# Expert feed-forward stage: POOL waits for a tile's addition one tile later, and the first-layer biases of all experts are loaded once

## Chip, cores and metric

One core of one Trainium2 chip. The metric is the device time of one execution in microseconds; the kernel before has a median of 1200.88 us in 3 runs (1197.31 to 1201.28).

## The reference, cut to what matters

The input `x` has 8 x 256 tokens of width 256. A gated MLP with 2 of 8 experts per batch entry feeds a linear attention; a projection with low-rank terms follows; and then a shared MLP and a mixture of 12 experts, of which each token uses 2. Only that last mixture is touched. In the reference it is dense:

```python
def _geglu(h):
    a, g = jnp.split(h, 2, axis=-1)
    return a * jax.nn.gelu(g, approximate=False)
...
logits = (xf @ Wr + br) / TAU
top_val, top_idx = jax.lax.top_k(logits, 2)
top_w = jax.nn.softmax(top_val, axis=-1)
...
h = jnp.einsum('nd,edh->enh', xf, We1) + be1[:, None, :]
yE = jnp.einsum('enh,ehd->end', _geglu(h), We2) + be2[:, None, :]
yr = jnp.einsum('end,ne->nd', yE, w)
```

`be1` is the first-layer bias (12 x 1536), `We1` 256 x 1536 and `We2` 768 x 256 per expert, all fp32.

## The kernel before

The earlier stages leave, in DRAM, the output with the shared part in it (`out`), and the tokens sorted by expert in slots of 256 (`x_slots`), each row with its weight and its row number in `out`. A table `tile_e` in SBUF says which expert each of NT = 27 tiles of 256 slots belongs to.

`stage_experts` runs the 27 tiles. Each tile is cut into NP = 3 pairs; pair q (j = q mod 3 within the tile) is one slice of 256 hidden columns: gate and up weights (two pieces of 128x512) and down weights (a third piece). One pair's three pieces come from DRAM as one row per partition with four bias values at its end (`ffn_w`, CHUNK + B1 wide), into one of RING = 6 buffers `w_raw`. For fp32 accuracy every operand is split in a high part (fp32r) and a remainder, and each product is three matmuls.

What each engine does in a pair q; every engine's order is written by hand, and the engines meet only through counting semaphores:
- **SyncE** loads, a tile at a time: `x_raw` (after `meta_ok`: POOL has taken the weights and rows out of the buffer two tiles back), then three `w_raw` (after `wd_lo_ok`: POOL has done the remainder of the slot six back).
- **TensorE**: `gate_up(q+1)` (24 matmuls of 256 columns), then `down(q)` (12 matmuls); after the first pair of a tile, `turn`: four transposes of the next tile's x (L1755). `down` waits for `wd_lo_ok` and `h_lo_ok`.
- **ScalarE**: gelu of the gate (L1670), after `g_ok` and after `wd_lo_ok`, since POOL has copied the biases in the same step; the high part of `hid` (L1679); the high parts of the weights of pair q+3 (L1659).
- **VectorE**: `hid` = (a + bias) x gelu (L1726), `h_lo` (L1730), the remainders of gate and up weights of pair q+3 (L1701); at j = 0 it copies the tile before out of PSUM into `yo` (L1717), after `yo_free`.
- **POOL**: the remainder of the down weights of pair q+3 (L1611) and the copy of four bias values (L1613); at j = 0 the output bias times the row weight (L1593) and the load of the next output bias (L1569); at j = 1 two indirect DMAs that add `yo` of the tile before to `out` at the rows in `row` (L1603); at j = 2 first the wait until these have landed (`added`), then the remainder, then `yo_free` and the copies of weights and rows of the next tile (L1580, L1581), which raise `meta_ok`.

The loop is peeled: tile 0, then a hardware loop over two tiles (6 pairs) per iteration, then two tiles.

Of the kernel before, what the change touches and what calls it, by code (L numbers as in the profile page):

```python
# [84 lines left out]
class Chip:  # L85


    def __init__(self, ins, out):
        self.xT = ins["xT"]
        self.cond_8 = ins["cond_8"]  # L90
        self.cond_w = ins["cond_w"]
        self.ffn_w = ins["ffn_w"]
        self.shared_w = ins["shared_w"]
        self.attn_w = ins["attn_w"]
        self.vec = ins["vec"]
        self.rows = ins["rows"]
        self.router = ins["router"]
        self.lora_w = ins["lora_w"]
        self.be2 = ins["be2"]
        self.consts = ins["consts"]  # L100
        self.out = out
# [1355 lines left out]
def stage_experts(nc, k):  # L1457


    with ExitStack() as ctx:  # L1460
# [6 lines left out]
        def sem(name):  # L1467
            return ctx.enter_context(nc.semaphore("e_" + name))
# [4 lines left out]
        STEPS = NT // 2  # L1473
        U = ES // P
        assert NT == 2 * STEPS + 1
        w_raw = [sb(f"w_raw{i}", [P, CHUNK + B1]) for i in range(RING)]
        w_hi = sb("w_hi", [P, RING, CHUNK], F32R)
        w_lo = sb("w_lo", [P, RING, CHUNK], F32R)
        ident = k.head_sb[:, C_ID:C_ID + P]
        b1 = sb("b1", [P, RING, B1])  # L1480
        b2 = [sb(f"b2_{i}", [P, D]) for i in range(2)]
        x_raw = [sb(f"x_raw{i}", [P, U, S_N]) for i in range(2)]
        wgt = [sb(f"wgt{i}", [P, U]) for i in range(2)]
        row = [sb(f"row{i}", [P, U], U32) for i in range(2)]
        b2w = [sb(f"b2w{i}", [P, U, D]) for i in range(2)]
        x_hi = [sb(f"x_hi{i}", [P, C, ES], F32R) for i in range(2)]
        x_lo = [sb(f"x_lo{i}", [P, C, ES], F32R) for i in range(2)]
# [8 lines left out]
        ps_t = ps("ps_t", [P, C, ES])  # L1496

        raw_in = [sem(f"raw_in{i}") for i in range(RING)]
        b_in = [sem(f"b_in{i}") for i in range(2)]
        x_in = [sem(f"x_in{i}") for i in range(2)]  # L1500
        w_hi_ok = sem("w_hi_ok")
# [3 lines left out]
        x_hi_ok = sem("x_hi_ok")  # L1505
        x_lo_ok = sem("x_lo_ok")
        meta_ok = sem("meta_ok")
        g_ok = sem("g_ok")
        a_ok = sem("a_ok")
        gelu_ok = sem("gelu_ok")  # L1510
# [28 lines left out]
        @block.sync  # L1539
        def _(sp):  # L1540
            def tile(it, half):
                t = it * 2 + half
                tt = span(t, 1)
                e = sp.value_load(k.tile_e[0:1, tt], min_val=0, max_val=E - 1)

                sp.wait_ge(meta_ok, t + 1)
                sp.dma_start(x_raw[half][:, :, :], x_v[:, tt, :, :].rearrange("p o u d -> p (o u) d")
                             ).then_inc(x_in[half], 16)
                for j in range(NP):
                    n = half * NP + j  # L1550

                    sp.wait_ge(wd_lo_ok, it * RING + n + 1)
                    sp.dma_start(w_raw[n][:, :], k.ffn_w[ds(e, 1), j].rearrange("e p n -> (e p) n")
                                 ).then_inc(raw_in[n], 16)

            with sp.Fori(0, STEPS) as it:
                for half in range(2):
                    tile(it, half)
            tile(STEPS, 0)

        @block.gpsimd
        def _(pool):
# [31 lines left out]
                ins.then_inc(b2w_ok, 1)  # L1594

            def may_add(it, half):
                pool.wait_ge(yo_ok, it * 2 + half + 3)

            def add(it, half):

                b = half % 2
                for u in range(U):
                    pool.indirect_dma_start(out=k.out, out_offset=bass.IndirectOffsetOnAxis(ap=row[b][:, u:u + 1], axis=0),  # L1603
                                            in_=yo[b][:, u, :], in_offset=None, compute_op=ALU.add).then_inc(added, 16)

            def down_tails(n, it):
                slot, cols = n % RING, slice(2 * PIECE, 3 * PIECE)
                pool.wait_ge(w_hi_ok, it * (3 * NQ) + 3 * n + 3)

                pool.wait_ge(w_lo_ok, it * (2 * NQ) + 2 * (n + 1))  # L1610
                pool.tensor_tensor(w_lo[:, slot, cols], w_raw[slot][:, cols], w_hi[:, slot, cols].bitcast(F32),  # L1611
                                   ALU.subtract)
                pool.tensor_copy(b1[:, slot, :], w_raw[slot][:, CHUNK:CHUNK + B1]).then_inc(wd_lo_ok, 1)  # L1613

            def pair(it, q):
                half, j = divmod(q, NP)

                if j == 0:
                    may_weight(it, half)
                if j == 1 and not is_first(it, q):  # L1620
                    may_add(it, half - 1)
                if j == 2 and not is_first(it, q):

                    pool.wait_ge(added, it * 64 + half * 32)
                if j == 2 and not is_last(it, q):
                    may_take(it, half + 1)
                if not is_last(it, q):
                    down_tails(q + NP, it)
                if j == 0:
                    weighted_bias(it, half)  # L1630
                    if not is_last(it, q):
                        if not is_first(it, q):

                            pool.wait_ge(b2w_ok, it * 2 + half)
                        bias(it, half + 1)
                if j == 1 and not is_first(it, q):
                    add(it, half - 1)
                if j == 2 and not is_first(it, q):
                    pool.sem_inc(yo_free, 1)
                if j == 2 and not is_last(it, q):  # L1640
                    take(it, half + 1)

# [2 lines left out]
            take(0, 0)  # L1645
            for n in range(NP):
                down_tails(n, 0)
            peeled(pool, pair)
            may_add(STEPS, 0)
            add(STEPS, 0)  # L1650
            pool.wait_ge(added, NT * 32)

        @block.scalar
        def _(act):
            def weight_heads(slot, landed, pieces=range(3)):
                act.wait_ge(raw_in[slot], landed)
                for i in pieces:
                    cols = slice(i * PIECE, (i + 1) * PIECE)
                    act.activation(w_hi[:, slot, cols], w_raw[slot][:, cols], ACT.Copy).then_inc(w_hi_ok, 1)  # L1659

            def x_heads(it, half):
                act.wait_ge(t_ok, it * 2 + half + 3)
                act.activation(x_hi[half % 2][:, :, :], ps_t[:, :, :], ACT.Copy).then_inc(x_hi_ok, 1)

            def pair(it, q):
                half, j = divmod(q, NP)
                act.wait_ge(g_ok, it * NQ + q + 1)
                act.wait_ge(wd_lo_ok, it * NQ + q + 1 + RING)
                for i in range(2):
                    act.activation(g_act[q % 2][:, i, :], ps_g[q % 2][:, i, :], ACT.Gelu,  # L1670
                                   bias=b1[:, q % RING, 2 + i:3 + i]).then_inc(gelu_ok, 1)
                if not is_last(it, q):
                    n = q + NP

                    weight_heads(n % RING, it * 16 + 16 * (1 + n // RING), (0,))
                act.wait_ge(down_ok, it * NQ + q + 1)
                for i in range(2):
                    act.wait_ge(hid_ok, it * (2 * NQ) + 2 * q + i + 5)
                    act.activation(h_hi[q % 2][:, i, :], hid[q % 2][:, i, :], ACT.Copy).then_inc(h_hi_ok, 1)  # L1679
                if not is_last(it, q):  # L1680
                    if j == 1:
                        x_heads(it, half + 1)
                    weight_heads(n % RING, it * 16 + 16 * (1 + n // RING), (1, 2))

            x_heads(0, 0)
            for n in range(NP):
                weight_heads(n, 16)
            peeled(act, pair)

        @block.vector  # L1690
        def _(dve):
            dve.sem_inc(x_lo_ok, 1)
            dve.sem_inc(hid_ok, 4)
            dve.sem_inc(yo_ok, 2)
# [25 lines left out]

            def pair(it, q):
                half, j = divmod(q, NP)
                dve.wait_ge(a_ok, it * NQ + q + 1)
                for i in range(2):
                    dve.wait_ge(gelu_ok, it * (2 * NQ) + 2 * q + i + 1)
                    dve.scalar_tensor_tensor(hid[q % 2][:, i, :], ps_a[q % 2][:, i, :], b1[:, q % RING, i:i + 1],  # L1726
                                             g_act[q % 2][:, i, :], ALU.add, ALU.mult).then_inc(hid_ok, 1)
                for i in range(2):
                    dve.wait_ge(h_hi_ok, it * (2 * NQ) + 2 * q + i + 1)
# [9 lines left out]
            x_tails(0, 0)  # L1739
            for n in range(NP):  # L1740
                weight_tails(n, 0)
            peeled(dve, pair)
            copy_out(STEPS, 0)

# [129 lines left out]
def packed(**i):  # L1874
# [4 lines left out]
    def mlp(gate, up, down, pairs):  # L1879
        out = []  # L1880
        for j in range(pairs):
# [14 lines left out]
        "xT": halves(f["x"].reshape(T, D).T),  # L1896
        "cond_8": f["cond_8"],
        "cond_w": np.stack(cond),
        "ffn_w": np.concatenate([ffn, be1.reshape(E, 2, FFN_PAIRS, PAIR // P, P).transpose(0, 2, 4, 1, 3).reshape(
            E, FFN_PAIRS, P, B1)], axis=3),  # L1900
        "shared_w": mlp(f["L0_ffn_Ws1"][:, :HS], f["L0_ffn_Ws1"][:, HS:], f["L0_ffn_Ws2"], HS // PAIR),
        "attn_w": cat(halves(f["L0_attn_in_proj_weight"].T), halves(f["L0_attn_out_w"].T),
                      halves(f["L0_cond2_W_base"].T), halves(f["L0_cond2_As"].reshape(P, D).T), bs),
# [23 lines left out]
```

## Time and profile before

| | |
|---|---|
| median of 3 runs | 1200.88 us |
| span of the profiled execution | 1198.8 us |
| TensorE matmul busy | 1073.8 us (90%) |
| VectorE busy | 800.2 us (67%) |
| ScalarE busy | 670.0 us (56%) |
| POOL busy | 496.1 us (41%) |
| expert stage, from its first load to the end | 779.8 to 1198.8 us |

The profile is one execution. A busy share is over the whole span, so a stage is read from stretches of its own. In the list of instructions the bracket behind one is the idle time of its engine before it, and what ended it by the trace. Where an instruction waits for several semaphores the trace names the one whose producer came last by its records, which isn't always the one that mattered. "PEld" is TensorE's weight load, "POOLq" POOL's sequencer, "SPq" SyncE's.

### The profile page before, as it was taken

The page shows a single profiled execution, that of the slowest core. Times are in us where ns is not written, and L with a number is a line of the kernel's source. Part 1 is how long each engine was busy: PE and PEld are TensorE (multiplying, and loading weights), DVE is VectorE, ACT ScalarE, POOL GpSimd, SP SyncE. Part 2 cuts the span into 40 slices and gives each one's busy share as a digit, 9 for nine tenths or more (in the row PEclk, how much of TensorE's full clock was granted, in tenths as well). Part 3 has the DMA queues.
Part 4 walks back from the last instruction along what each step waited for, and adds up shares of the span by engine and source line. Part 5 has one row for each costly group of instructions (what it writes and reads, how often), then busy time and mean ns, then how long its engine had stood idle before and what let it go on. Part 6 is the DMA issues. An engine that isn't in the chain of part 4 may idle for free. (4 is left out here: it accounts for less than half of the span.)

```text
span 1198.8 us, 24662 instructions
## 1 busy us (share of the span) xinstructions
PE 1073.8 (90%) x8390; PEld 1020.4 (85%) x8390; DVE 800.2 (67%) x1449; ACT 670.0 (56%) x1360; POOL 496.1 (41%) x541
## 2 busy tenths in 40 slices
PE   6999999999999958788985989779999999899994
PEld 6999999999999947677764878679989989898893
DVE  6655657575665767887886653369766676666772
ACT  5655546454554626666664433267666666666661
POOL 0060000000000035566552346047777777777775
PEclk9999999999999989999997989979999999999997
DMA  7585325252532311000000024176666666666662
GB/s 257 196 265 204 129 92 173 75 194 75 208 115 97 106 47 44 2 18 1 17 19 1 0 89 158 36 275 202 202 202 202 202 202 202 202 202 203 210 193 31
DMA packets 56916, 160.22 MB, mean 134 GB/s; under 512 B 14385, under 2 KB 32434, under 8 KB 56722
## 3 DMA queue, kind: packets, MB, share of 16 engines
q1 hardware_dynamic: 43938, 137.05, 31.7%
q0 software_dynamic: 12912, 22.25, 9.2%
q8 instruction: 47, 0.77, 0.3%
q14 instruction: 19, 0.16, 0.0%
HBM read 136.38 MB, written 20.80 MB: 131 GB/s over the span
## 5 line engine op out<-in xcount | busy, mean ns | idle before, releaser
L1659 ACT ACTIVATE e_w_hi<-e_w_raw 128x512 fp32r<-128x512 f32 x243 | 143.2, 624 | 44.9 <-DMA e_w_raw<-in_ffn_w 44.9
L607 POOL TENSOR_SCALAR b_v_lo<-b_frame 128x4096 fp32r<-128x4096 f32 x1 | 10.9, 10904 | 352.6 <-DVE b_frame L852 352.6
L1611 POOL TENSOR_TENSOR e_w_lo<-e_w_raw,e_w_hi 128x512 fp32r<-128x512 f32 x81 | 106.0, 1309 | 84.2 <-DMA out<-e_yo,e_row 36.2
L348 DVE TENSOR_TENSOR a_w_lo<-a_w_raw,a_w_hi 128x512 fp32r<-128x512 f32 x204 | 128.4, 685 | 1.4 <-ACT a_w_hi L278 1.4
L421 PE MATMUL a_ps_g<-a_x_hi,a_w_hi 128*128 128x256 f32 x384 | 109.8, 286 | 12.5 <-DVE a_x_lo L353 9.6
L1790 PE MATMUL e_ps_o<-e_w_hi,e_h_hi 128*128 128x256 f32 x324 | 96.1, 297 | 27.1 <-DVE e_h_lo L1730 26.6
L1701 DVE TENSOR_TENSOR e_w_lo<-e_w_raw,e_w_hi 128x512 fp32r<-128x512 f32 x162 | 114.0, 744 | 4.4 <-ACT e_w_hi L1659 4.4
L288 ACT ACTIVATE a_g_act<-a_ps_g 128x512 f32<-128x512 f32 x96 | 57.3, 597 | 103.9 <-PE a_ps_u L423 103.9
L361 DVE SCALAR_TENSOR_TENSOR a_hid<-a_ps_u,a_w_col,a_g_act 128x512 f32<-128x512 f32 x96 | 72.0, 750 | 63.7 <-ACT a_g_act L288 63.7
L278 ACT ACTIVATE a_w_hi<-a_w_raw 128x512 fp32r<-128x512 f32 x204 | 112.6, 616 | 3.3 <-DMA a_w_raw<-in_cond_w 3.3
L291 ACT ACTIVATE a_h_hi<-a_hid 128x512 fp32r<-128x512 f32 x96 | 60.6, 632 | 92.0 <-PE a_ps_d L442 54.0
L440 PE MATMUL a_ps_d<-a_h_hi,a_w_hi 128*128 128x256 f32 x384 | 109.2, 284 | 2.8 <-DVE a_h_lo L364 2.7
L364 DVE TENSOR_TENSOR a_h_lo<-a_hid,a_h_hi 128x512 fp32r<-128x512 f32 x96 | 66.5, 693 | 67.0 <-ACT a_h_hi L291 67.0
L421 PE MATMUL a_ps_u<-a_x_hi,a_w_hi 128*128 128x256 f32 x384 | 109.2, 284 | 0.0
L422 PE MATMUL a_ps_u<-a_x_lo,a_w_hi 128*128 128x256 f32 x384 | 109.2, 284 | 0.0
L423 PE MATMUL a_ps_g<-a_x_hi,a_w_lo 128*128 128x256 f32 x384 | 109.2, 284 | 0.0
L422 PE MATMUL a_ps_g<-a_x_lo,a_w_hi 128*128 128x256 f32 x384 | 109.2, 284 | 0.0
L423 PE MATMUL a_ps_u<-a_x_hi,a_w_lo 128*128 128x256 f32 x384 | 109.2, 284 | 0.0
L1730 DVE TENSOR_TENSOR e_h_lo<-e_hid,e_h_hi 128x256 fp32r<-128x256 f32 x162 | 74.8, 494 | 50.9 <-ACT e_h_hi L1679 47.9
L441 PE MATMUL a_ps_d<-a_h_lo,a_w_hi 128*128 128x256 f32 x384 | 108.6, 283 | 0.0
L442 PE MATMUL a_ps_d<-a_h_hi,a_w_lo 128*128 128x256 f32 x384 | 108.6, 283 | 0.0
L630 POOL TENSOR_TENSOR b_sm_lo<-b_sm,b_sm_hi 128x512 fp32r<-128x512 f32 x64 | 85.1, 1330 | 54.4 <-ACT b_sm_hi L711 54.1
(224 smaller groups left out, 3830.6 us busy)
## 6 DMA issues: line engine op xcount, KB each, us to landing
e_w_raw<-in_ffn_w SPq DMA_DIRECT2D x81, 770.0 KB, 6.5
a_w_raw<-in_cond_w SPq DMA_DIRECT2D x68, 768.0 KB, 4.4
x_slots<-a_slots POOLq DMA_DIRECT2D x27, 258.0 KB, 5.3
e_x_raw<-x_slots SPq DMA_DIRECT2D x27, 258.0 KB, 2.7
e_b<-in_be POOLq DMA_DIRECT2D x27, 128.0 KB, 5.3
a_x_raw<-in_xT SPq DMA_DIRECT2D x8, 256.0 KB, 5.4
b_x_raw<-in_xT SPq DMA_DIRECT2D x8, 256.0 KB, 3.2
d_x_raw<-x SPq DMA_DIRECT2D x8, 256.0 KB, 2.4
```

Of the source, the lines that this page charges most:

```text
L278: act.activation(w_hi[:, slot, i * PIECE:(i + 1) * PIECE], w_raw[raw][:, i * PIECE:(i + 1) * PIECE], ACT.Copy).then_inc(w_hi_ok, 1)
L348: dve.tensor_tensor(w_lo[:, slot, cols], w_raw[raw][:, cols], w_hi[:, slot, cols].bitcast(F32), ALU.subtract).then_inc(w_lo_ok, 1)
L421: pe.matmul(o, wh, x_hi[half][:, c, :], start=(c == 0), stop=False)
L422: pe.matmul(o, wh, x_lo[half][:, c, :], start=False, stop=False)
L423: mm = pe.matmul(o, wl, x_hi[half][:, c, :], start=False, stop=(c == C - 1))
L440: pe.matmul(o, wh, hh, start=(ql == 0 and d == 0 and i == 0), stop=False, skip_group_check=True)
L441: pe.matmul(o, wh, hl, start=False, stop=False, skip_group_check=True)
L442: mm = pe.matmul(o, wl, hh, start=False, stop=(ql == BQ - 1 and i == 1), skip_group_check=True)
L1611: pool.tensor_tensor(w_lo[:, slot, cols], w_raw[slot][:, cols], w_hi[:, slot, cols].bitcast(F32), ALU.subtract)
L1659: act.activation(w_hi[:, slot, cols], w_raw[slot][:, cols], ACT.Copy).then_inc(w_hi_ok, 1)
L1701: dve.tensor_tensor(w_lo[:, slot, cols], w_raw[slot][:, cols], w_hi[:, slot, cols].bitcast(F32), ALU.subtract).then_inc(w_lo_ok, 1)
L1790: pe.matmul(o, hh, wh, start=(j == 0 and u == 0 and i == 0), stop=False, skip_group_check=True)
```

## The change

Two things change in `stage_experts`.

1. POOL's wait for the additions moves from j = 2 of the same tile into `may_add`, ahead of the next tile's additions. There POOL also raises `yo_free`, copies the row numbers from `row` to a new buffer `goal`, and waits for that copy; the indirect DMAs read `goal`, since `row` is overwritten at j = 2. POOL's loop is peeled by two more tiles and one iteration shorter at its start.
2. The biases leave `ffn_w` (rows are CHUNK wide) and come as one array `ffn_b` (128 x 12 x 12 values), loaded by SyncE ahead of its first tile. POOL's copies are gone. ScalarE and VectorE load the expert of the tile from `tile_e` into a register at j = 0, and their instructions read the bias at that register's address. ScalarE's wait for `wd_lo_ok` before gelu is gone.

```diff
-        w_raw = [sb(f"w_raw{i}", [P, CHUNK + B1]) for i in range(RING)]
+        w_raw = [sb(f"w_raw{i}", [P, CHUNK]) for i in range(RING)]
...
-        b1 = sb("b1", [P, RING, B1])
+        b1 = sb("b1", [P, E, NP * B1])
...
+            sp.dma_start(b1[:, :, :], k.ffn_b).then_inc(b1_in, 16)
             with sp.Fori(0, STEPS) as it:
...
             def may_add(it, half):
+                b = half % 2
+                if not (isinstance(it, int) and it == 0 and half == 0):
+
+                    pool.wait_ge(added, it * 64 + half * 32)
+                    pool.sem_inc(yo_free, 1)
+                pool.tensor_copy(goal[b][:, :], row[b][:, :]).then_inc(goal_ok, 1)
                 pool.wait_ge(yo_ok, it * 2 + half + 3)
+                pool.wait_ge(goal_ok, it * 2 + half + 1)
...
-                    pool.indirect_dma_start(out=k.out, out_offset=bass.IndirectOffsetOnAxis(ap=row[b][:, u:u + 1], axis=0),
+                    pool.indirect_dma_start(out=k.out, out_offset=bass.IndirectOffsetOnAxis(ap=goal[b][:, u:u + 1], axis=0),
...
-                                   ALU.subtract)
-                pool.tensor_copy(b1[:, slot, :], w_raw[slot][:, CHUNK:CHUNK + B1]).then_inc(wd_lo_ok, 1)
+                                   ALU.subtract).then_inc(wd_lo_ok, 1)
...
-                if j == 2 and not is_first(it, q):
-
-                    pool.wait_ge(added, it * 64 + half * 32)
...
-                if j == 2 and not is_first(it, q):
-                    pool.sem_inc(yo_free, 1)
...
-            peeled(pool, pair)
+            for q in range(NP + NQ):
+                pair(0, q)
+            with pool.Fori(1, STEPS - 1) as it:
+                for q in range(NP, NP + NQ):
+                    pair(it, q)
+            for q in range(NP, NP + NQ):
+                pair(STEPS - 1, q)
...
+                if j == 0:
+                    e_act[0] = act.value_load(k.tile_e[0:1, span(it * 2 + half, 1)], min_val=0, max_val=E - 1)
                 act.wait_ge(g_ok, it * NQ + q + 1)
-                act.wait_ge(wd_lo_ok, it * NQ + q + 1 + RING)
                 for i in range(2):
                     act.activation(g_act[q % 2][:, i, :], ps_g[q % 2][:, i, :], ACT.Gelu,
-                                   bias=b1[:, q % RING, 2 + i:3 + i]).then_inc(gelu_ok, 1)
+                                   bias=b1[:, ds(e_act[0], 1), j * B1 + 2 + i:j * B1 + 3 + i]).then_inc(gelu_ok, 1)
...
+                if j == 0:
+                    e_dve[0] = dve.value_load(k.tile_e[0:1, span(it * 2 + half, 1)], min_val=0, max_val=E - 1)
...
-                    dve.scalar_tensor_tensor(hid[q % 2][:, i, :], ps_a[q % 2][:, i, :], b1[:, q % RING, i:i + 1],
+                    dve.scalar_tensor_tensor(hid[q % 2][:, i, :], ps_a[q % 2][:, i, :],
+                                             b1[:, ds(e_dve[0], 1), j * B1 + i:j * B1 + i + 1],
```

## Rows read from the trace of the kernel before

**Rows 1.** The page: busy us, share of the span, instructions of each engine.

```profile
PE 1073.8 (90%) x8390; PEld 1020.4 (85%) x8390; DVE 800.2 (67%) x1449; ACT 670.0 (56%) x1360; POOL 496.1 (41%) x541
```

**Rows 2.** Instructions in order of time (start, duration, engine, line): TensorE's transposes, L1755.

```profile
810.45 0.60 PE L1755 MATMUL e_ps_t<-head_sb,e_x_raw 128*128 128x128 f32 x4
823.60 0.60 PE L1755 MATMUL e_ps_t<-head_sb,e_x_raw 128*128 128x128 f32 x4
...
1159.59 0.60 PE L1755 MATMUL e_ps_t<-head_sb,e_x_raw 128*128 128x128 f32 x4
```

**Rows 3.** Stretches: length; busy PE, PEld, DVE, ACT, POOL; PEclk; DMA share; GB/s.

```profile
793.00:830.00 37.00, 36.89 (x313) 36.72 (x313) 34.77 (x62) 29.78 (x67) 27.60 (x32) 1.00 0.66 232
...
1007.00:1066.00 59.00, 54.12 (x446) 52.49 (x445) 40.34 (x84) 37.83 (x87) 44.93 (x52) 1.00 0.65 200
```

**Rows 4.** Waits, 880 to 1155 us: who, for what: us, times, longest.

```profile
ACT e_g_act L1670 <- POOL e_b L1613: 49.0, 19, 2.9
...
POOL e_w_lo L1611 <- DMA out<-e_yo,e_row: 23.6, 9, 2.7
POOL e_w_lo L1611 <- DVE e_w_lo L1701: 19.9, 8, 2.6
...
POOL e_w_lo L1611 <- ACT e_w_hi L1659: 5.4, 2, 2.8
```

**Rows 5.** Instructions in order of time: POOL over one tile.

```profile
1033.23 1.28 POOL L1611 TENSOR_TENSOR e_w_lo<-e_w_raw,e_w_hi 128x512 fp32r<-128x512 f32 x1 [0.24 <-POOL e_row L1581]
...
1041.55 1.56 POOL L1603 DMA_INDIRECT out<-e_yo,e_row  x1 [0.30 <-issue]
1045.95 1.78 POOL L1611 TENSOR_TENSOR e_w_lo<-e_w_raw,e_w_hi 128x512 fp32r<-128x512 f32 x1 [2.85 <-ACT e_w_hi L1659]
...
1048.53 1.30 POOL L1611 TENSOR_TENSOR e_w_lo<-e_w_raw,e_w_hi 128x512 fp32r<-128x512 f32 x1 [0.42 <-POOL e_row L1581]
```

**Rows 6.** The view of line L1603, the indirect DMAs, whole span.

```profile
DMA to landing us min/median/max: 3.7/3.9/5.0
```

**Rows 7.** Instructions in order of time: a weight load, and ScalarE's first use.

```profile
1033.83 1.50 SPq L1553 DMA_DIRECT2D e_w_raw<-in_ffn_w  x3
...
1039.22 0.63 ACT L1659 ACTIVATE e_w_hi<-e_w_raw 128x512 fp32r<-128x512 f32 x1 [2.70 <-DMA e_w_raw<-in_ffn_w]
```

**Rows 8.** Groups by line, 880 to 1155 us: count, busy, mean ns, idle before.

```profile
L1701 DVE TENSOR_TENSOR e_w_lo<-e_w_raw,e_w_hi 128x512 fp32r<-128x512 f32 x112 | 77.0, 727 | 0.0
...
L1613 POOL COPY e_b<-e_w_raw 128x4 f32<-128x4 f32 x56 | 15.3, 274 | 0.0
...
L1581 POOL COPY e_row<-e_x_raw 128x2 uint32<-128x2 uint32 x19 | 3.4, 178 | 0.0
```

**Rows 9.** Instructions in order of time: SyncE at the stage's start.

```profile
779.80 0.40 SPq L1547 DMA_DIRECT2D e_x_raw<-x_slots  x1
780.48 1.53 SPq L1553 DMA_DIRECT2D e_w_raw<-in_ffn_w  x3
```

**Rows 10.** The view of line L1568, POOL's register load: ns min/median/max, 860 to 1155.

```profile
L1568 POOLq FUSED_REGOPS  x40: 37/94/159, 871.2 to 1152.1; - x40
L1568 POOLq TENSOR_LOAD <-tile_e x20: 290/292/303, 871.2 to 1151.7; - x20
```

**Rows 11.** Instructions in order of time: `h_lo` and the `down` that needs it.

```profile
814.98 1.85 DVE L1730 TENSOR_TENSOR e_h_lo<-e_hid,e_h_hi 128x256 fp32r<-128x256 f32 x2
...
817.94 0.28 PE L1790 MATMUL e_ps_o<-e_w_hi,e_h_hi 128*128 128x256 f32 x1
```

**Rows 12.** Groups by line, 803.6 to 830 us.

```profile
L1701 DVE TENSOR_TENSOR e_w_lo<-e_w_raw,e_w_hi 128x512 fp32r<-128x512 f32 x13 | 11.1, 888 | 0.0
```

**Rows 13.** Instructions in order of time: the end of the kernel.

```profile
1184.78 0.41 PE L1792 MATMUL e_ps_o<-e_w_hi,e_h_lo 128*128 128x256 f32 x1
1185.23 0.88 DVE L1717 SCALAR_TENSOR_TENSOR e_yo<-e_ps_o,e_wgt,e_b2w 128x256 f32<-128x256 f32 x2 [2.73 <-PE e_ps_o L1792]
1188.82 1.56 POOL L1603 DMA_INDIRECT out<-e_yo,e_row  x1 [2.93 <-DMA out<-e_yo,e_row]
```

More of the change, by code:

```diff
@@ L92, in __init__ @@
         self.ffn_w = ins["ffn_w"]
+        self.ffn_b = ins["ffn_b"]
         self.shared_w = ins["shared_w"]
@@ L1484, in stage_experts @@
         row = [sb(f"row{i}", [P, U], U32) for i in range(2)]
+        goal = [sb(f"goal{i}", [P, U], U32) for i in range(2)]
         b2w = [sb(f"b2w{i}", [P, U, D]) for i in range(2)]
@@ L1498, in stage_experts @@
         raw_in = [sem(f"raw_in{i}") for i in range(RING)]
+        b1_in = sem("b1_in")
         b_in = [sem(f"b_in{i}") for i in range(2)]
@@ L1507, in stage_experts @@
         meta_ok = sem("meta_ok")
+        goal_ok = sem("goal_ok")
         g_ok = sem("g_ok")
@@ L1654, in _ @@
         def _(act):
+            e_act = [None]
             def weight_heads(slot, landed, pieces=range(3)):
@@ L1687, in _ @@
                 weight_heads(n, 16)
+            act.wait_ge(b1_in, 16)
             peeled(act, pair)
@@ L1691, in _ @@
         def _(dve):
+            e_dve = [None]
             dve.sem_inc(x_lo_ok, 1)
@@ L1741, in _ @@
                 weight_tails(n, 0)
+            dve.wait_ge(b1_in, 16)
             peeled(dve, pair)
@@ L1898, in packed @@
         "cond_w": np.stack(cond),
-        "ffn_w": np.concatenate([ffn, be1.reshape(E, 2, FFN_PAIRS, PAIR // P, P).transpose(0, 2, 4, 1, 3).reshape(
-            E, FFN_PAIRS, P, B1)], axis=3),
+        "ffn_w": ffn,
+        "ffn_b": be1.reshape(E, 2, FFN_PAIRS, PAIR // P, P).transpose(4, 0, 2, 1, 3).reshape(P, E, FFN_PAIRS * B1),
         "shared_w": mlp(f["L0_ffn_Ws1"][:, :HS], f["L0_ffn_Ws1"][:, HS:], f["L0_ffn_Ws2"], HS // PAIR),
```

## The prediction

> **What bounds the kernel now.** Read the page's busy times and its 40 slices first: TensorE is 90% busy over the span and POOL 41% [rows 1], which seems to clear POOL. The share is an average over stages; only the expert stage, the last third, is touched by the change, so read that stage by itself. Its pulse is best taken from TensorE's four transposes (`turn`), which come once per tile: 13.15 us from the one at 810.45 to the one at 823.60, but 335.99 us for the 23 tiles from there to the last one at 1159.59, so 14.61 us each [rows 2]. Nothing in the work differs between the two stretches. Next, the table of stretches: from 793 to 830 us TensorE is busy for 36.89 of 37.00 us, from 1007 to 1066 for 54.12 of 59.00, at a granted clock of 1.00 in both (2.4 GHz) [rows 3]. So the early tiles run at TensorE's own pace and the later ones don't; something takes 1.46 us per tile.
>
> The waits between 880 and 1155 us say what. ScalarE's gelu waits 49.0 us for POOL's copy of the first-layer biases, 19 times, once per tile [rows 4]. And POOL, before its down-weight remainder (L1611), waits 23.6 us for the addition to the output, plus 19.9 us and 5.4 us which the view puts on VectorE and ScalarE. These two are mislabelled: POOL's instructions in order [rows 5] show the same gap, at the same place in each tile, after the second indirect DMA. In that example the gap of 2.85 us ends at 1045.95; the DMA issued at 1041.55, with the median of 3.9 us from issue to landing [rows 6], lands about 1045.45. The gelu of that same slot is already waiting for POOL, so ScalarE's and VectorE's parts of its weights, made three pairs ahead, were ready long before. All 19 gaps are therefore one wait: `wait_ge(added, ...)` at j == 2. It costs (23.6 + 19.9 + 5.4) / 19 = 2.57 us per tile of POOL's time. From the L1611 at 1033.23 to that at 1048.53 POOL has no other gap over 0.5 us, and what waits behind it (the take of the next tile) also holds SyncE's loads: the weights of the tile are issued at 1033.83, and ScalarE gets the first at 1039.22 after 2.70 us of idling [rows 7]. So POOL is the bound from about 830 us on; TensorE's 90% hides it.
>
> **Part 1: the wait for the addition goes one tile later.** Before, POOL issued tile T's two additions at j == 1 and waited for them to land at j == 2, about 4 us later. After, it waits for them before issuing tile T+1's, about 13 us later; a landing takes 3.9 us, at most 5.0 [rows 6]. So the whole 2.57 us of wait go, not a part. Queued behind the wait are the goal copy, the j == 1 remainder and the new additions; VectorE's copy of the output waits for `yo_free`, now signalled at POOL's j == 1, still two pairs before VectorE's next copy in the same buffer's turn. Added per tile: one tiny copy of the row numbers (`goal`) and the wait for it. The nearest rows are the copy of `row`, 0.178 us, and the gap of 0.24 us that follows it [rows 5, 8]: 0.42 us; bounds 0.2 (some is hidden by the semaphore wait beside it) to 0.8 (both doubled). I take 0.5. The addition reads `goal` instead of `row`, the same size: nothing.
>
> **Part 2: the biases.** POOL loses three copies per tile of 0.274 us each [rows 8]: 0.82 us, all on its chain. ScalarE also loses its wait for POOL before each gelu, so POOL's remainder is then needed only by the `down` matmuls, later in the pair. Added: one load of 128 x 576 B ahead of SyncE's first tile. It delays the stage's first load; between two issues there SyncE takes 0.68 us (779.80 to 780.48) [rows 9], and TensorE waits for that first load, so this is on the path: +0.7 us, bounds 0.3 and 1.5 (as much again for its bytes in the queues). The biases land before the first weights, which are queued behind them, so no gelu waits for them.
>
> Added on ScalarE and on VectorE: once per tile a load of the expert number into a register, and six operands at a register's address. The trace shows the load on POOL only: 0.29 us, and with its register operations and the gaps between them about 0.6 us [rows 10], done while a 1.28 us instruction runs. With what surrounds it I allow 1.0 us. ScalarE has 7 of 37 us free in the early stretch, VectorE 2.2 [rows 3]. A sequencer works ahead of its engine when instructions are queued, so I take 0 us on the path; at worst it is exposed fully on both. The cover is the time by which `h_lo` is ready before `down` needs it: VectorE ends at 816.83, TensorE starts at 817.94, so 1.1 us [rows 11] in the tightest pair that I found in the early stretch. The six operands: nothing in the trace is like them; one register operation takes 0.04 to 0.16 us [rows 10], so 0 to 0.1 us each, taken as 0, under running instructions.
>
> **What is late next.** POOL per tile: 14.61 - 2.57 - 0.82 + 0.5 = 11.7 us, less than TensorE's 13.15. VectorE, measured where all run in step, is 34.77 / 37.00 busy [rows 3], 12.4 us per tile. DMA moved 232 GB/s in that stretch against 200 later [rows 3]; a tile's 200 x 14.61 = 2.92 MB in 13.15 us needs 222. So TensorE is next at 13.15 us, a rate the trace has already held for three tiles.
>
> One thing speaks against trusting that. VectorE's `w_lo` takes 888 ns when it runs in step with POOL and 727 when POOL lags [rows 8, 12]. After the change the two are in step in every tile. The Trainium skill ("SBUF — State Buffer", Who interferes with whom) says that a VectorE instruction with two SBUF inputs and a POOL instruction that reads SBUF shut each other out for a whole instruction; by that rule the 12.4 us is the figure to use for the whole stage rather than the 10.1 us (40.34 / 59.00 of 14.61) of the lagging part. I use it; the rows alone give it.
>
> **The sum, against the profiled execution's 1198.8 us span.**
> - 23 tiles from the transpose at 823.60 to the last: 335.99 - 23 x 13.15 = 33.5 us saved.
> - From the last transpose (1159.59) to the end of the last matmul (1184.78 + 0.41 = 1185.19) [rows 2, 13] it is 25.6 us. Without POOL in the way there are 4 x 24 + 5 x 12 = 156 matmuls at (13.15 - 0.35) / 108 = 0.1185 us (0.35 being my estimate for the four transposes), 18.5 us, plus 0.35, plus about 0.5 for the last gelu-to-`h_lo` chain: 19.3. Saved 6.3.
> - The last addition is issued at 1188.82 although VectorE ended at 1186.11, because POOL waited for the tile before [rows 13]. With 0.2 us for the semaphore: 2.5 saved. The tail after it stays.
> - The start: 0.7 lost.
> Together 33.5 + 6.3 + 2.5 - 0.7 = 41.6 us: span 1157.2. The median of the runs, 1200.88, is 2.1 us over the profiled span, so 1159.3 us.
>
> **The rivals.**
> 1. VectorE becomes the bound. 12.4 + 1.0 (register load fully exposed) + 6 x 0.1 = 14.0 us per tile; 23 x 0.85 = 19.5 more: 1179 us. For it: only 2.2 us free in 37. Against: the sequencer works ahead, and POOL's three small copies, which helped to shut VectorE out, are gone.
> 2. DMA becomes the bound. For it: additions now overlap the next loads. Against: 232 GB/s and 66% share in the early stretch. At 215 GB/s, 13.6 us per tile: 1170 us.
> 3. The change doesn't do what it says: the wait is as long one tile later, since additions land slowly under load. Then only 0.82 - 0.5 us per tile go: 23 x 0.3 = 7.4, less the start's 0.7: 1194 us. Against: landing never took over 5.0 us, against 13.
> 4. Slower. The register-addressed operand makes ScalarE's and VectorE's sequencers start each instruction only once the address is worked out and the engine is empty: no overlap. The nearest price is the 0.30 us between POOL's two indirect DMAs (the idle time before the one at 1041.55) [rows 5]: VectorE 12.4 + 1.0 + 6 x 0.3 = 15.2 us per tile, 23 x 0.59 = 13.6 lost in the middle, 6.3 + 2.5 still saved, 0.7 lost at the start: 1206 us. The tile takes longer than now from 0.2 us per operand on, and the kernel is slower from 0.26 on, where the middle also eats the 8.1 us won at the ends. Against: POOL's own register operations for the bias load, 0.16 us the longest, ran beside an instruction and left no gap [rows 10].
>
> **Chances.** Forecast 0.84, rival 1 0.07, rival 2 0.02, rival 3 0.03, rival 4 0.04. The forecast's own spread: 13.15 to 13.4 per tile (+6), start 0.3 to 1.5, the runs' own spread of 4: 1154 to 1168. For 8 in 10, and towards rivals 1 and 2 since the register cost is unseen: 1152 to 1174. About 0.3%, 3.6 us, is what a measurement can tell: faster 0.93, same 0.03 (rival 3 at its upper end and part of rival 4), slower 0.04.
>
> **What would show it.** Transposes 13.15 to 13.3 us apart to the end; no gap at POOL's j == 2 remainder, and POOL idle instead for VectorE's `w_lo`; TensorE over 99% busy from 793 to about 1140; no wait of gelu for POOL; weights issued more than a tile ahead; POOL's last addition within 0.5 us of VectorE's last. Wrong if TensorE waits for `h_lo` while VectorE shows no idle time (rival 1), if ScalarE waits for weights (rival 2), or if the indirect DMA still releases POOL (rival 3).

## The result, and the profile after

The kernel after takes 1180.05 us (median of 4 runs, 1178.92 to 1181.03), a ratio of 0.9839 to before with a 95% interval of [0.9819, 0.9858]. The kernel before, run again beside it, has a median of 1200.1 us in 4 runs. The forecast was 1159.3 with a range of 1152 to 1174: the sign was right, the size was not. 41.6 us were expected and 20.1 came. The profiled execution has a span of 1177.3 us.

The page after (busy us, share of the span, instructions), beside [rows 1]; VectorE has gained 72 us of busy time with one instruction more:

```profile
PE 1061.4 (90%) x8390; PEld 1012.9 (86%) x8390; DVE 871.9 (74%) x1450; ACT 674.0 (57%) x1361; POOL 526.4 (45%) x487
```

TensorE's transposes, the pulse of [rows 2] (start, duration):

```profile
799.04 0.60 PE L1776 MATMUL e_ps_t<-head_sb,e_x_raw 128*128 128x128 f32 x4
812.06 0.60 PE L1776 MATMUL e_ps_t<-head_sb,e_x_raw 128*128 128x128 f32 x4
...
864.00 0.60 PE L1776 MATMUL e_ps_t<-head_sb,e_x_raw 128*128 128x128 f32 x4
...
1142.54 0.60 PE L1776 MATMUL e_ps_t<-head_sb,e_x_raw 128*128 128x128 f32 x4
```

Up to 864.00 they are (864.00 - 799.04) / 5 = 12.99 us apart, a little less than the 13.15 forecast. From there to the last it is (1142.54 - 864.00) / 20 = 13.93. Something takes 0.93 us per tile again, and the stretches (columns of [rows 3]) say which engine:

```profile
793.00:830.00 37.00, 37.00 (x313) 37.00 (x312) 31.27 (x59) 28.75 (x65) 25.85 (x26) 0.97 0.71 247
830.00:860.00 30.00, 30.00 (x261) 30.00 (x260) 29.41 (x46) 22.16 (x50) 27.47 (x25) 1.00 0.68 210
...
1007.00:1066.00 59.00, 55.99 (x473) 55.17 (x474) 57.87 (x91) 41.85 (x95) 54.59 (x48) 1.00 0.71 226
```

VectorE is full from about 830 on (29.41 of 30.00 us), while TensorE still has no gap there; its gaps begin at 864, when what VectorE had done ahead is used up (that last step is my reading). Before, VectorE was busy for 40.34 of the last 59 us; now it is for 57.87, 98%. Its work hasn't grown, its instructions have. The groups by line, 880 to 1130 us (count, busy, mean ns, idle before), beside [rows 8]:

```profile
L1718 DVE TENSOR_TENSOR e_w_lo<-e_w_raw,e_w_hi 128x512 fp32r<-128x512 f32 x108 | 128.5, 1228 | 0.0
L1623 POOL TENSOR_TENSOR e_w_lo<-e_w_raw,e_w_hi 128x512 fp32r<-128x512 f32 x54 | 82.3, 1524 | 11.4 <-POOL e_row L1586 5.9 <-ACT e_w_hi L1673 5.5
...
L1750 DVE TENSOR_TENSOR e_h_lo<-e_hid,e_h_hi 128x256 fp32r<-128x256 f32 x108 | 54.3, 526 | 5.0
L1745 DVE SCALAR_TENSOR_TENSOR e_hid<-e_ps_a,e_b,e_g_act 128x256 f32<-128x256 f32 x108 | 46.7, 471 | 0.0
...
L1586 POOL COPY e_row<-e_x_raw 128x2 uint32<-128x2 uint32 x19 | 32.4, 1706 | 0.0
```

`w_lo` takes 1228 ns in the mean against 727 before and 888 in the stretch in step [rows 8, 12]. POOL's copy of two columns, `row`, goes from 178 ns to 1706, but most of that is no lost time: its record overlaps those of the instructions ahead of it, behind the indirect DMA. `hid`, whose main operand is in PSUM, is as long as ever (471 ns).

The waits, 880 to 1130 us. Those of [rows 4] are gone: no gelu waits for POOL, and POOL doesn't wait for the addition. ScalarE and TensorE now wait for VectorE:

```profile
ACT e_h_hi L1694 <- DVE e_hid L1745: 74.7, 54, 2.8
...
PE e_ps_o L1811 <- DVE e_h_lo L1750: 11.9, 18, 0.8
```

One tile in order of time, POOL first, then VectorE (an entry with x2 is two instructions):

```profile
1025.41 1.41 POOL L1623 TENSOR_TENSOR e_w_lo<-e_w_raw,e_w_hi 128x512 fp32r<-128x512 f32 x1 [0.31 <-ACT e_w_hi L1673]
1026.98 1.90 POOL L1615 DMA_INDIRECT out<-e_yo,e_goal  x1 [0.16 <-ACT e_w_hi L1673]
1029.18 1.56 POOL L1615 DMA_INDIRECT out<-e_yo,e_goal  x1 [0.30 <-issue]
1030.18 1.88 POOL L1623 TENSOR_TENSOR e_w_lo<-e_w_raw,e_w_hi 128x512 fp32r<-128x512 f32 x1
```

```profile
1022.09 1.28 DVE L1718 TENSOR_TENSOR e_w_lo<-e_w_raw,e_w_hi 128x512 fp32r<-128x512 f32 x2
...
1024.98 2.38 DVE L1718 TENSOR_TENSOR e_w_lo<-e_w_raw,e_w_hi 128x512 fp32r<-128x512 f32 x2
...
1029.76 3.46 DVE L1718 TENSOR_TENSOR e_w_lo<-e_w_raw,e_w_hi 128x512 fp32r<-128x512 f32 x2
```

POOL's remainder at j = 2 now comes straight behind the second indirect DMA; the gap of 2.85 us in [rows 5] is closed. POOL has fallen a pair behind VectorE, and at this place meets its `w_lo`. Three pairs of `w_lo` take 1.28, 2.38 and 3.46 us: 3.3 us per tile in which VectorE is held, 2.2 of them where the j = 2 remainder stands. By this reading POOL's old wait was also the gap in which VectorE got through. The experiments test that. Why POOL comes to lie a pair behind isn't shown.

### The profile page after: what moved, and what is told of

Read it like the earlier page. It is cut to its first block and busy times, and to the rows that moved or that the text cites. A ratio compares the mean times of both kernels' runs of the same rounds, so it can differ in the third digit from the quotient of the medians.

```text
span 1177.3 us, 25038 instructions
## 1 busy us (share of the span) xinstructions
PE 1061.4 (90%) x8390; PEld 1012.9 (86%) x8390; DVE 871.9 (74%) x1450; ACT 674.0 (57%) x1361; POOL 526.4 (45%) x487
## 5 line engine op out<-in xcount | busy, mean ns | idle before, releaser
L1718 DVE TENSOR_TENSOR e_w_lo<-e_w_raw,e_w_hi 128x512 fp32r<-128x512 f32 x162 | 181.9, 1163 | 4.0 <-ACT e_w_hi L1673 4.0
L1623 POOL TENSOR_TENSOR e_w_lo<-e_w_raw,e_w_hi 128x512 fp32r<-128x512 f32 x81 | 122.4, 1512 | 32.1 <-DVE e_w_lo L1718 17.5
L1694 ACT ACTIVATE e_h_hi<-e_hid 128x256 fp32r<-128x256 f32 x162 | 65.1, 419 | 104.0 <-DVE e_hid L1745 104.0
L1811 PE MATMUL e_ps_o<-e_w_hi,e_h_hi 128*128 128x256 f32 x324 | 92.6, 286 | 14.2 <-DVE e_h_lo L1750 14.2
```

The costliest lines, as they stand in the source:

```text
L1718: dve.tensor_tensor(w_lo[:, slot, cols], w_raw[slot][:, cols], w_hi[:, slot, cols].bitcast(F32), ALU.subtract).then_inc(w_lo_ok, 1)
L1811: pe.matmul(o, hh, wh, start=(j == 0 and u == 0 and i == 0), stop=False, skip_group_check=True)
```

## The experiments

Theory A, after that trace: VectorE is held by POOL's work that reads SBUF, above all by the remainder queued behind the indirect DMA. Rival R: the new register loads and operands at a register's address slow VectorE (the priced form of rival 1). All times are medians, ratios to the kernel before. Only e3 and e5 leave something out of the result: e3 the choice of the expert's bias, e5 most of the low part of the down weights.

**e1_wait_only**: before, with part 1 alone (the added line is in `may_add`, the removed ones at j = 2).

```diff
+                    pool.wait_ge(added, it * 64 + half * 32)
...
-                if j == 2 and not is_first(it, q):
-                    pool.wait_ge(added, it * 64 + half * 32)
```

> Part 1 alone: the wait for the additions one tile later and the copy of the rows to goal; biases as before (in the weight rows, copied by POOL, gelu waits for POOL). Theory A (with the wait gone VectorE is the bound, because its SBUF-SBUF instructions are held up by POOL's, which now follow each other without a gap): the three small POOL copies stay and hold VectorE up too, so a tile takes 14.0 to 14.5 us and the run 1182 to 1194 us. Rival R (the registers of part 2 make VectorE slow): nothing here uses them on VectorE, so TensorE's 13.0 us per tile is reached to the end, 1160 to 1164 us.

**1180.4 us**, 0.9826 [0.981, 0.9842]: the whole gain of the change, with the biases still in the weights' rows and no register on VectorE. Stretches of e1:

```profile
1007.00:1066.00 59.00, 57.30 (x473) 56.27 (x472) 57.78 (x90) 42.33 (x96) 54.61 (x60) 1.00 0.72 219
```

VectorE is as full as after the change. So part 1 makes both the gain and the new bound. The two kernels aren't alike in all: e1 has no load of biases at the stage's start, and its early tiles are 13.32 us apart (825.61 to 865.57) instead of 12.99; both come up again below.

**e2_biases_only**: the kernel after, with the wait back in its old place, at j = 2.

```diff
-                    pool.wait_ge(added, it * 64 + half * 32)
...
+                if j == 2 and not is_first(it, q):
+                    pool.wait_ge(added, it * 64 + half * 32)
```

> Part 2 alone: biases loaded once and read at a register's address; POOL still waits at j == 2 for the tile's own addition. Theory A: POOL stays the bound at 14.61 - 0.82 = 13.8 us per tile, and its wait leaves VectorE a gap in which w_lo isn't held up: 1180 to 1186 us, w_lo about 730 ns. Rival R: VectorE pays for the registers here too, 14.0 us or more per tile and VectorE without idle time, 1184 to 1192 us, w_lo still long.

**1196.77 us**, 0.9968 [0.9955, 0.998], outside both forecasts. Over the same 23 tiles as in [rows 2] it takes 14.32 us per tile instead of 14.61 ((1157.38 - 827.96) / 23), so of the 0.82 us of POOL's copies only 0.3 come off. POOL's wait stays, and ScalarE waits for weights for 73.7 us between 880 and 1150; why the rest of the copies' time isn't won stays open.

**e3_fixed_address**: the kernel after without register loads, all biases from one fixed address.

```diff
-                    e_dve[0] = dve.value_load(k.tile_e[0:1, span(it * 2 + half, 1)], min_val=0, max_val=E - 1)
...
-                                             b1[:, ds(e_dve[0], 1), j * B1 + i:j * B1 + i + 1],
+                                             b1[:, 0:1, j * B1 + i:j * B1 + i + 1],
```

> The changed kernel with every gelu and hid reading the bias of expert 0 at a fixed address, and no register load on ScalarE or VectorE: the biases are those of the wrong expert. Theory A: registers cost nothing, 1178 to 1181 us, w_lo still about 1200 ns. Rival R: the whole 0.9 us per tile comes back, 13.0 us per tile, 1160 to 1164 us.

**1180.23 us**, 0.9834 [0.9815, 0.9852], the same as after, with VectorE just as full (57.78 of 59 us from 1007). R falls: the registers cost nothing that these runs can tell (e1, which has none of them, is as slow too).

**e4_hold_pool**: the kernel after, and POOL holds its j = 2 remainder back until VectorE has done the two `w_lo` of its next pair, the ones that it meets. It adds a wait and takes nothing away.

```diff
+                if j == 2 and not is_last(it, q) and not is_first(it, q) and not is_last(it, q, 2):
+                    pool.wait_ge(w_lo_ok, it * (2 * NQ) + 2 * (q + NP + 2))
                 down_tails(it, q, slot)
```

> The changed kernel in which POOL's remainder at j == 2 also waits for VectorE's next two w_lo (those of one pair later), so that it no longer follows the second indirect DMA at once. One wait more, no work less. Theory A: the w_lo that takes 2.86 us in the changed kernel falls to 0.68, 2.2 us of VectorE's 13.9 per tile are free, TensorE becomes the bound at 13.0 to 13.3: 1160 to 1167 us. Rival R: VectorE's own cost stays, and an added wait can only lose: 1180 to 1190 us.

**1160.88 us**, 0.9666 [0.9649, 0.9682]: one more wait on POOL makes the kernel 19.2 us faster. Stretches of e4, POOL's order, and VectorE's:

```profile
1007.00:1066.00 59.00, 59.00 (x512) 59.00 (x511) 48.40 (x95) 45.96 (x102) 53.20 (x51) 1.00 0.75 223
```

```profile
1032.04 1.58 POOL L1615 DMA_INDIRECT out<-e_yo,e_goal  x1 [0.30 <-issue]
1033.81 1.29 POOL L1623 TENSOR_TENSOR e_w_lo<-e_w_raw,e_w_hi 128x512 fp32r<-128x512 f32 x1 [0.18 <-DVE e_w_lo L1721]
```

```profile
1032.29 1.28 DVE L1721 TENSOR_TENSOR e_w_lo<-e_w_raw,e_w_hi 128x512 fp32r<-128x512 f32 x2
```

Both `w_lo` run at full speed (1.28 us for two) beside the second indirect DMA's issue, so the issue by itself doesn't hold VectorE; the remainder behind it does. The wait costs POOL 0.18 us, and VectorE's `w_lo` takes 761 ns in the mean (880 to 1120 us). VectorE's busy time per tile falls from 57.87 / 59 x 13.93 = 13.7 to 48.40 / 59 x 12.98 = 10.6 us, and TensorE shows no idle time. Theory A stands as to the order of the two engines; whether it is POOL's reading that does the harm, e4 doesn't tell.

**e5_pool_reads_little**: the kernel after, where POOL's remainder reads 64 columns and fills the other 448 with zeros.

```diff
-                pool.tensor_tensor(w_lo[:, slot, cols], w_raw[slot][:, cols], w_hi[:, slot, cols].bitcast(F32),
-                                   ALU.subtract).then_inc(wd_lo_ok, 1)
+                part, rest = slice(2 * PIECE, 2 * PIECE + 64), slice(2 * PIECE + 64, 3 * PIECE)
+                pool.tensor_tensor(w_lo[:, slot, part], w_raw[slot][:, part], w_hi[:, slot, part].bitcast(F32),
+                                   ALU.subtract)
+                pool.memset(w_lo[:, slot, rest].bitcast(F32), 0.0).then_inc(wd_lo_ok, 1)
```

> The changed kernel in which POOL computes its remainder for 64 of the 512 columns and writes zeros to the other 448: most of the down weights' low part is left out. POOL's write stays, its read of SBUF nearly goes. Theory A (VectorE's instructions with two SBUF inputs are held up while POOL reads SBUF): w_lo falls from 1.25 to about 0.75 us, TensorE is the bound at 13.0 us per tile, 1159 to 1164 us. Rival Q (VectorE is held up by the issue of the indirect DMAs or by POOL's writes, not by the remainder's reads): the long w_lo at j == 2 stays over 2 us and the run at 1172 us or more.

**1156.03 us**, 0.9626 [0.961, 0.9643], below the range that was given for A. `w_lo` on VectorE takes 685 ns in the mean and TensorE is full. This fits A, but it doesn't show that POOL's reading does the harm: the edit also makes POOL shorter (42.3 of 59 us), so that POOL is ahead and waits for VectorE. The remainder on POOL, 880 to 1120 us:

```profile
L1624 POOL TENSOR_TENSOR e_w_lo<-e_w_raw,e_w_hi 128x64 fp32r<-128x64 f32 x56 | 29.4, 525 | 59.3 <-DVE e_w_lo L1720 59.3
```

With 59.3 us of such waits the two are kept apart here as well. In order of time no `w_lo` of VectorE meets POOL's remainder or its zeros, so reading isn't told from writing.

**e7_short_gap**: the kernel after, with POOL waiting at j = 2 for the first of the two additions only (one semaphore for each).

```diff
-        added = sem("added")
+        added = [sem(f"added{u}") for u in range(U)]
...
+                if j == 2 and not is_last(it, q) and not is_first(it, q):
+                    pool.wait_ge(added[0], it * 32 + half * 16)
```

> The changed kernel in which POOL's remainder at j == 2 waits for the landing of the tile's first indirect DMA (not the second): a gap of 0.2 to 0.5 us behind the second DMA instead of none (changed kernel) or 2.5 us (before); nothing is said to VectorE. If what hurts is that the remainder stands queued directly behind the DMA, so that one w_lo is held through both: that w_lo falls under 2 us and the run is at 1161 to 1168 us. If POOL must be kept off VectorE's w_lo by order, as in the run with the hold: a short gap gives little, 1173 to 1180 us.

**1174.4 us**, 0.9777 [0.976, 0.9793]. `w_lo` is down to 829 ns, but ScalarE waits for weights again. The waits of e7, 880 to 1120 us:

```profile
ACT e_w_hi L1678 <- DMA e_w_raw<-in_ffn_w: 36.0, 17, 3.0
```

POOL's gap ahead of the remainder is 0.26 us at 1027.88 and 0.49 at 1041.80. So a short gap of another origin gives back 5.7 us of the 19.2 that e4 gives: it frees `w_lo`, but `h_lo`, VectorE's other instruction with both inputs in SBUF, goes from 530 to 604 ns (880 to 1120 us). By the traces the meetings have in part moved there. Why ScalarE waits for weights again isn't shown.

**e6_wait_only_hold**: e1 with e4's wait; asks what part 2 is worth once VectorE isn't held up.

> Part 1 alone with the hold of the run before last (POOL's j == 2 remainder also waits for VectorE's next two w_lo): what part 2 is worth once VectorE isn't held up. The start is 1.5 to 2 us earlier without the load of all biases (first weights used 5.2 us after the first load's issue instead of 7.9), and POOL's three copies fit into its slack: 1158 to 1160 us. If the copies hold VectorE up so much that it stays the bound: 1165 us or more.

**1167.92 us**, 0.9724 [0.9708, 0.974], 7.0 us more than e4. But TensorE is busy for 59.00 of 59.00 us here too, with 498 matmuls in place of 512: it is full and slower, 59 / 498 = 0.1185 us per matmul against 59 / 512 = 0.1152. The instructions and the granted clock (1.00) are the same. What differs is where the operands lie: `x_hi` starts at byte 139104 of each partition in e6 and at 139392 in e4, 32 and 0 modulo 64, since the biases take another number of bytes ahead of it.

**e9_shift_32_bytes** tests that: e8 (below) with 32 bytes that nothing uses behind `b1`.

```diff
         b1 = sb("b1", [P, E, NP * B1])
+        sb("spare", [P, 8])
```

> The run with the hold and the late biases, with an unused tensor of 32 bytes per partition put ahead of x_raw, x_hi, x_lo, h_hi and h_lo; nothing else. In the kernels with part 2 TensorE's full pace is 12.98 us per tile, in those without it 13.15 to 13.3, at the same granted clock; part 2 also moves x_hi from byte 139040 to 139392 of the partition, from 32 past a multiple of 64 to a multiple of 64. If the address sets the pace: 13.2 to 13.3 us per tile, 6 to 8 us more, 1162 to 1165 us. If it is something else in part 2 (POOL's copies, the wider weight rows): unchanged, 1154 to 1157 us.

**1164.2 us**, 0.9694 [0.9677, 0.9712], against 1155.57 without the 32 bytes. The same stretch, first of e8, then of e9:

```profile
1007.00:1066.00 59.00, 59.00 (x511) 59.00 (x511) 48.59 (x95) 46.35 (x102) 53.07 (x53) 1.00 0.74 234
```

```profile
1007.00:1066.00 59.00, 59.00 (x498) 59.00 (x497) 45.55 (x95) 44.80 (x98) 51.65 (x50) 1.00 0.70 211
```

So 32 bytes cost 8.6 us, and the tile goes from 12.99 to (1131.25 - 798.14) / 25 = 13.32 us. The edit moves everything behind it, so which operand matters (`x_hi`, `x_lo`, `h_hi`, `h_lo`) isn't settled.

Nor is it the remainder modulo 64 alone, and e2 shows that. It has part 2 but no `goal`, so its `x_hi` starts at 139328, 64 bytes ahead of the place in e4 and also at a multiple of 64. Its early tiles, with TensorE full, are (868.13 - 801.19) / 5 = 13.39 us apart, the slowest of all. The stretch from 830 to 860 us, first of e2, then of e4:

```profile
830.00:860.00 30.00, 30.00 (x253) 30.00 (x253) 27.19 (x49) 22.79 (x51) 23.22 (x21) 1.00 0.66 203
```

```profile
830.00:860.00 30.00, 30.00 (x261) 30.00 (x260) 24.80 (x50) 23.46 (x52) 27.14 (x27) 1.00 0.80 250
```

Put together, for tiles in which TensorE is full: 12.95 to 13.02 us in every kernel with `x_hi` at 139392; 13.15 at 139040 (before), 13.32 at 139104 (e1, e6) and at 139424 (e9), 13.39 at 139328 (e2). Which property of the address counts is open.

**e10_wait_only_hold_moved**: e6 with spare bytes, so that `x_hi` starts at 139392 as in e4.

> The other side of the same question: part 1 alone with the hold, biases still in the weight rows and copied by POOL, but with room left so that x_hi, x_lo, h_hi and h_lo stand at the changed kernel's addresses (x_hi at byte 139392). If the address sets the pace: 12.98 us per tile, 1167.9 becomes 1157 to 1161 us. If not: 13.3 us per tile and 1166 to 1169 us.

**1163.96 us**, 0.969 [0.9662, 0.9719], with runs from 1159.4 to 1166.74, between the two ranges that were given. Stretches of e10:

```profile
948.00:1007.00 59.00, 59.00 (x511) 59.00 (x510) 57.38 (x93) 44.85 (x99) 54.18 (x64) 1.00 0.71 217
1007.00:1066.00 59.00, 58.08 (x492) 57.11 (x490) 56.88 (x93) 42.18 (x96) 54.42 (x65) 1.00 0.72 224
```

The faster matmuls come back (x511), and VectorE is again nearly full: by my reading, with POOL's three bias copies in each tile the hold doesn't fit so well. By the medians 4.0 of the 7.0 us come back with the address and 3.1 stay with the copies, but the split is blurred by the spread of these runs.

**e8_hold_late_biases**: e4, with the load of the biases behind SyncE's first tile instead of ahead of it.

```diff
+            tile(0, 0)
             sp.dma_start(b1[:, :, :], k.ffn_b).then_inc(b1_in, 16)
-            with sp.Fori(0, STEPS) as it:
+            tile(0, 1)
+            with sp.Fori(1, STEPS) as it:
```

> The run with the hold, with the biases' load issued after the first tile's loads instead of ahead of them. If the load in front delays the first weights: ScalarE's first use comes back from 7.9 to about 5.2 us after the first issue, and 1.5 to 2 us are won: 1159 us. If it is the narrower weight row or chance, nothing changes: 1161 us.

**1155.57 us**, 0.9619 [0.9603, 0.9635]. SyncE's first issues and ScalarE's first use of weights, after the change and then in e8:

```profile
778.19 0.35 SPq L1560 DMA_DIRECT2D e_b<-in_ffn_b  x1
779.58 0.40 SPq L1551 DMA_DIRECT2D e_x_raw<-x_slots  x1
```

```profile
787.46 1.67 ACT L1673 ACTIVATE e_w_hi<-e_w_raw 128x512 fp32r<-128x512 f32 x3 [3.44 <-DMA e_w_raw<-in_ffn_w]
```

```profile
781.44 0.39 SPq L1551 DMA_DIRECT2D e_x_raw<-x_slots  x1
```

```profile
786.52 1.67 ACT L1678 ACTIVATE e_w_hi<-e_w_raw 128x512 fp32r<-128x512 f32 x3 [0.65 <-DMA e_w_raw<-in_ffn_w]
```

From the issue of `x_raw` to the first weights it is 7.88 us after the change and 5.08 in e8 (5.18 before). With the small load ahead the first weights come 2.8 us later, of which about 2 reach the second tile's transposes (the first of the pulse): these come 19.46 us behind `x_raw` after, 17.49 before, 17.78 in e8. Other kernels with the load ahead have 18.31 (e7) to 19.70 (e5), so 2 us is good to 1 us either way. `x_raw` itself, which is next behind the biases, isn't late: the first transposes come 2.68 us behind its issue after (782.26) and 2.71 before. Why only the weights are isn't shown; in e6, without the load, they are 7.54 us behind too.

**e12_late_biases_only**: the kernel after with e8's load order and no hold.

> The changed kernel with the biases' load after the first tile's loads, without the hold. If the load in front costs what the stage's start shows (1 to 2 us, ScalarE's first use of weights 7.9 instead of 5.1 us after the first issue), 1178 to 1179 us; VectorE stays the bound at 13.9 us per tile from about the sixth tile on. If the hold and the late load only work together, 1180 us.

**1178.35 us**, 0.9811 [0.9787, 0.9834], with runs from 1176.14 to 1181.47: 1.7 us less than after, which these runs can't tell from nothing. Its late tiles are 13.93 us apart ((1142.73 - 864.09) / 20), as after. While VectorE is the bound, an earlier start gives little: its last transposes come at 1142.73, after the change at 1142.54. With the hold it shows: the last transposes come at 1123.93 in e8 and at 1125.92 in e4, 2.0 us earlier. The 5.3 us between the medians of e4 and e8 are more than that; their profiled spans (1158.7 and 1156.5) differ by 2.2, e8's being its slowest run, and the rest isn't explained.

**e11_hold_late_biases_end**: e8, with the last tile's output bias moved behind its addition.

> The run with the hold and the late biases, and at the last tile POOL computes the weighted output bias after the additions of the tile before instead of ahead of them, so that these are issued 2.3 us earlier and the last addition waits less for them. Expected: 2 to 3 us less at the end, 1152.5 to 1154 us. If the last addition is held by something else: 1155.6 us as before.

**1154.67 us**, 0.9614 [0.9601, 0.9628], the lowest of all, though not told apart from e8. POOL at the end, after the change and in e11:

```profile
1160.77 1.61 POOL L1615 DMA_INDIRECT out<-e_yo,e_goal  x1 [0.76 <-POOL e_goal L1607]
...
1166.54 0.18 POOL L1607 COPY e_goal<-e_row 128x2 uint32<-128x2 uint32 x1 [2.30 <-DMA out<-e_yo,e_goal]
1167.49 1.57 POOL L1615 DMA_INDIRECT out<-e_yo,e_goal  x1 [0.76 <-POOL e_goal L1607]
```

```profile
1140.96 0.19 POOL L1609 COPY e_goal<-e_row 128x2 uint32<-128x2 uint32 x1 [0.41 <-DMA out<-e_yo,e_goal]
1141.91 1.60 POOL L1617 DMA_INDIRECT out<-e_yo,e_goal  x1 [0.76 <-DVE e_yo L1741]
```

After the change VectorE's last copy ends at 1162.68 + 0.88 = 1163.56, and the last addition goes out 3.9 us later: it waits for the additions of the tile before, which POOL issued late, and then for the copy to `goal` and the 0.76 us behind it (1166.54 to 1167.49, 0.95 us of the 3.9). In e11 the wait for the additions is nearly gone.

## Why the prediction was wrong

- **What bounds the kernel before**: right. All of the mislabelled waits were one wait; e1, which moves it alone, has the whole gain, and no POOL gap for the addition is left in the loop.
- **Part 1's cost per tile**: nearly right in itself. `goal` takes 436 ns in the mean and leaves a gap of 0.31 before the remainder, in all 0.7 us against my 0.5, within the bounds.
- **Part 2**: its register side was right at 0 (e3). Its value was small as long as something else binds, 4 us alone (e2). The start was undersized: 1.97 us in this profile (19.46 - 17.49) instead of 0.7, beyond my upper bound of 1.5. I priced the issue on SyncE; what came on top is that the first weights were late, and why they were isn't shown.
- **What is late next, the step that failed.** "VectorE, measured where all run in step, is 34.77 / 37.00 busy, 12.4 us per tile", and "I use it" for the whole stage. That stretch showed how often the two engines collide in one alignment: POOL was then in step and idle ahead of its remainders, waiting for `w_lo`, and such a wait keeps them apart. It was no upper figure. In the kernel before:

```profile
805.69 1.30 POOL L1611 TENSOR_TENSOR e_w_lo<-e_w_raw,e_w_hi 128x512 fp32r<-128x512 f32 x1 [1.68 <-DVE e_w_lo L1701]
```

  With POOL packed and one pair behind, the collisions fell on other instructions: `w_lo` 1228 ns instead of 888, VectorE 13.7 us of work per tile and 13.93 with its gaps. The prediction named the very mechanism and even expected "POOL idle instead for VectorE's `w_lo`"; that idle time didn't come by itself, and e4, which puts it there with a semaphore, gives 1160.88 us. The Trainium skill ("SBUF — State Buffer", Who interferes with whom) gives the rule, a whole instruction's exclusion; 1.28 us for two `w_lo` without POOL, 3.46 with it, and `hid` unmoved at 471 ns agree; that it takes a POOL instruction that reads SBUF, no run here shows. It tells who shuts out whom, not how often.
- **The sum, against the profiled execution.** Forecast span 1157.2, measured 1177.3, 20.1 more: 20 tiles x (13.93 - 13.15) = 15.6 from the failed step; 1.3 from the start (1.97 - 0.7), less 0.2 since `x_raw` was issued that much earlier (779.58 against 779.80), which the change has no part in; -0.8 because the first five tiles ran at 12.99 and not 13.15; and 4.4 at the end, where I had 39.2 - 6.3 - 2.5 = 30.4 us behind the last transpose and it took 1177.3 - 1142.54 = 34.8. Of these 4.4 us 0.8 are TensorE's (20.1 us to its last matmul, not 19.3) and nearly all the rest is the last addition, issued 3.9 us behind VectorE's copy in place of 0.2. The 2.5 us to be saved there weren't: the change keeps the wait for the tile before ahead of the last addition, and I put it at nothing without a reason. The terms add up to 20.3, the rounding included.
- **Rival 1** gave 1179 us, and VectorE did become the bound, but its reason, a register load on the path, is disproved by e3. The chance of 0.07 belonged to that reason; VectorE held by POOL deserved one of its own, since only 2.2 us in 37 were free.
- **TensorE's own pace** of 13.15 was not its floor: part 2 and `goal` move `x_hi` from 139040 to 139392, where it is 12.98, which hid part of the miss. The prediction doesn't have this, so that much of the closeness is luck. What e9's forecast says of the kernels with part 2, 12.98 us per tile, doesn't hold for e2 (13.39).
- **A slip**: the lagging part's 40.34 / 59.00 of 14.61 is 10.0 us, not 10.1; nothing rests on it.

Open: why VectorE is held from 1029.76 on, while the record of the remainder begins at 1030.18 and the indirect DMA's issue ends at 1030.74; why POOL falls a pair behind; which matmul operand's address sets the pace, and by which rule; and the part of e8's gain that the start doesn't cover.

## What to carry to other kernels

Before taking a wait off the bounding engine, ask what ran in its gap: if another engine holds it up where the two overlap, price that engine in the new alignment, not from the best stretch of the old one, and think of a cheap semaphore that keeps the two apart (here one wait, 19 us). And when an edit changes the size of a buffer, look at where the operands behind it now start, before the time is credited to the edit.

## What the runs showed of the hardware

- Matmuls of 128 x 256 fp32r operands follow each other at 0.1155 us when `x_hi` starts at byte 139392 of each partition, and at 0.1185 us when it and all behind it are moved by 32 bytes, at the same granted clock of 1.00 (2.4 GHz): 8.6 us, 0.7% of this kernel (e8, e9). A move by 64 bytes the other way is no better (30 us / 253 = 0.1186, e2), so the remainder modulo 64 isn't the rule.
- POOL loses little by the meeting that costs VectorE 2.2 us: its remainder and two copies behind the second indirect DMA take 1030.74 to 1033.25, 2.5 us, after the change, and 1033.81 to 1035.88, 2.1 us, in e4. The 1706 ns of a copy's record are mostly overlap: in e5, where no `w_lo` is held, the same copy is recorded with 1243 ns.
- The issue of an indirect DMA on POOL doesn't hold VectorE: two `w_lo` take 1.28 us beside one (e4).
- An operand at a register's address costs ScalarE and VectorE nothing measurable (e3).
